# A scan's accumulating DMAs, each issued directly behind its own product, with a marker addition in front

### What does this kernel compute?

```python
def step(h, inps):
    dt_t, B_t, C_t, u_t = inps
    dA = jnp.exp(dt_t[..., None] * A)
    h = h * dA + dt_t[..., None] * B_t[:, None, :] * u_t[..., None]
    y = jnp.einsum('bds,bs->bd', h, C_t)      # sum over the 16 states s
    return (h, y)
...
y = ys.transpose(1, 0, 2) + u * D_param
y = y * jax.nn.silu(z)
return y @ W_out.T
```

### Which lines change?

`may_add` and `add` become one function. Each product is followed by its own waits (for that product, and for the previous addition of the same half), a 128x1 addition that carries these waits, and the DMA. At the border between two groups, the first product of the new group moves behind the first gate. The order of the products themselves stays.

```diff
-                def may_add(g, s, half):
+                def add(g, into, s, half):
                     i = DS * g + s
+                    y, h = into[:, two(half), :], hbuf[s % 2][:, two(half), :]
                     pool.wait_ge(hp_done, 2 * i + 1 + half)
                     if s == 0 and half == 0:
                         pool.wait_ge(skip_ready, g + 1)
                     if s > 0:
                         pool.wait_ge(y_moved[half], 16 * i)
-
-                def add(into, s, half):
-                    y, h = into[:, two(half), :], hbuf[s % 2][:, two(half), :]
+                    pool.tensor_tensor(half_bn[:, half:half + 1], consts[:, 0, 0:1], consts[:, 0, 0:1], ALU.add)
                     pool.dma_start(y, h, accum_op=ALU.add).then_inc(y_moved[half], 16)
 
                 for s in range(DS):
                     half = s % 2
                     if mix and s == 0:
-                        may_add(f, DS - 1, 0)
                         product(f, DS - 1, 1)
-                        add(yacc[1 - par], DS - 1, 0)
-                        may_add(f, DS - 1, 1)
-                        pool.tensor_tensor(half_bn[:, 0:1], consts[:, 0, 0:1], consts[:, 0, 0:1], ALU.add)
-                        add(yacc[1 - par], DS - 1, 1)
-                        if scan:
-                            product(k, 0, 0)
+                        add(f, yacc[1 - par], DS - 1, 1)
                     if mix and s in (0, 1):
                         y, z = yacc[1 - par][:, two(half), :], zs[:, two(half), :]
                         pool.wait_ge(y_moved[half], 16 * DS * (f + 1))
                         pool.wait_ge(zs_ready, DC * f + 2 * half + 2)
                         pool.tensor_tensor(y, y, z, ALU.mult).then_inc(gated, 1)
                     if scan and s > 0:
-                        may_add(k, s - 1, 0)
                         product(k, s - 1, 1)
-                        add(yacc[par], s - 1, 0)
+                        add(k, yacc[par], s - 1, 1)
...
-                    if scan and s > 0:
-                        may_add(k, s - 1, 1)
+                    if scan:
                         product(k, s, 0)
-                        add(yacc[par], s - 1, 1)
-                    elif scan and not mix:
-                        product(k, 0, 0)
+                        add(k, yacc[par], s, 0)
```

### What does the profiler show before the change?

How to read it: one execution, slowest core, us unless ns; L and a number is a source line. 1 busy time by engine, 2 the same in 40 slices (tenths; PEclk the granted TensorE clock), 3 DMA queues, 4 the chain that set the end, 5 groups by cost and what they waited for, 6 DMA issues and landing times.

```text
span 5274.2 us, 54554 instructions
## 1 busy us (share of the span) xinstructions
PE 4201.9 (80%) x13184; PEld 2440.0 (46%) x13184; DVE 4395.6 (83%) x5290; ACT 3565.5 (68%) x6434; POOL 4127.3 (78%) x2776
## 2 busy tenths in 40 slices
PE   3258888888888888888888888888888788888789
PEld 1124444444444454444444444444544454444455
DVE  4888888888888888888888888888888888888861
ACT  4566766777666776666776766777676677676653
POOL 3888788888788888787888787888788888888860
PEclk7669999999999999999999999999999999999999
DMA  4666666666667666666666667666676766666650
GB/s 116 146 146 138 150 144 148 143 141 144 143 143 152 144 137 145 142 146 148 144 137 141 145 147 148 146 136 147 144 150 142 149 141 147 137 149 141 148 118 8
DMA packets 253445, 735.74 MB, mean 139 GB/s; under 512 B 30240, under 2 KB 30512, under 8 KB 252528
## 3 DMA queue, kind: packets, MB, share of 16 engines
q0 software_dynamic: 147456, 536.94, 51.8%
q1 hardware_dynamic: 105584, 194.39, 13.2%
HBM read 176.52 MB, written 17.83 MB: 37 GB/s over the span
## 4 chain that ended last, share of the span: by engine, by line
DMA 36%; issue 20%; POOL 17%; PE 12%; ACT 9%; DVE 6%; POOLq 1%; SPq 0%; DVEq 0%; ACTq 0%
DMA yacc<-hbuf 36%; POOL hbuf L843 10%; PE f_ps L268 4%; DVE hbuf L723 3%; POOL yacc L855 2%; ACT da L481 2%; PE r_ps L310 2%; PE f_ps L302 2%; DVE dtu L699 2%; PE r_ps L321 1%; ACT h L521 1%; POOL ln_scale L828 1%; POOL zs L894 1%; DVE dbu_ps L713 1%; PE r_ps L386 1%
## 5 line engine op out<-in xcount | busy, mean ns | idle before, releaser
L843 POOL TENSOR_TENSOR hbuf<-hbuf,c_s 128x1024 f32<-128x1024 f32 x1024 | 2546.1, 2486 | 598.8 <-DMA yacc<-hbuf 419.9
L723 DVE TENSOR_TENSOR_SCAN hbuf<-da,dbu_ps 128x512 f32<-128x512 f32 x2048 | 2382.1, 1204 | 430.0 <-DMA yacc<-hbuf 417.3
L713 DVE TENSOR_TENSOR dbu_ps<-dtu,b_ps 128x512 f32<-128x512 f32 x2048 | 1309.9, 684 | 88.9 <-PE b_ps L263 60.2
L481 ACT ACTIVATE da<-dt,vec 128x508 f32<-128x508 f32 x2048 | 1343.4, 707 | 44.7 <-DVE hbuf L723 37.5
L521 ACT ACTIVATE h<-f_ps,bn 128x512 f32<-128x512 f32 x1024 | 787.8, 769 | 770.2 <-PE f_ps L268 767.6
L268 PE MATMUL f_ps<-h,w_s 128*128 128x512 f32 x2048 | 1020.2, 636 | 61.0 <-ACT h L521 57.9
L268 PE MATMUL f_ps<-t_t,w_s 128*128 128x512 f32 x2048 | 995.2, 618 | 90.1 <-DVE t_acc L681 89.1
L302 PE MATMUL f_ps<-wo_s,h 128*128 128x256 f32 x4096 | 1034.1, 381 | 0.9 <-ACT h L521 0.9
L855 POOL DMA_DIRECT2D yacc<-hbuf x1024 | 1027.8, 1005 | 4.3 <-issue 3.5
L321 PE MATMUL r_ps<-x_t,w_in_s 128*128 128x512 f32 x1024 | 592.4, 708 | 341.7 <-DVE dtu L699 180.0
L302 PEld LDWEIGHTS f_ps<-wo_s,h 128*128 128x128 f32 x4096 | 740.1, 191 | 204.7 <-issue 124.9
(11 more groups left out here) (88 smaller groups left out, 3710.2 us busy)
## 6 DMA issues: line engine op xcount, KB each, us to landing
yacc<-hbuf POOLq DMA_DIRECT2D x1024, 512.0 KB, 6.1
c_s<-c_hbm SPq DMA_DIRECT2D x512, 256.0 KB, 3.6
x_in<-in_x SPq DMA_DIRECT2D x32, 512.0 KB, 7.2
t_acc<-in_x SPq DMA_DIRECT2D x32, 512.0 KB, 7.2
out_y<-t_acc SPq DMA_DIRECT2D x32, 512.0 KB, 7.0
w_s<-in_w SPq DMA_DIRECT2D x2, 2048.0 KB, 9.9
wo_s<-in_wo SPq DMA_DIRECT2D x1, 2048.0 KB, 16.6
w_in_s<-in_w_in SPq DMA_DIRECT2D x1, 1024.0 KB
```

The source lines that it names most:

```text
L481: ins = act.activation(by_time(da[s % 2][:, d, :], 1), by_time(dt[par][:, d, :], 1), ACT.Exp, scale=a_neg[:, d, s:s + 1])
L713: dve.tensor_tensor(dbu_ps[:, c % 2, :], dtu[par][:, c, :], b_ps[s % 2][:, :], ALU.mult).then_inc(dbu_done, 1)
L723: dve.tensor_tensor_scan(hbuf[s % 2][:, c, :], da[s % 2][:, c, :], dbu_ps[:, c % 2, :], 0.0, ALU.mult, ALU.add).then_inc(scan_done, 1)
L843: pool.tensor_tensor(h, h, c, ALU.mult).then_inc(hp_done, 1)
```

### How fast was the old version?

| what | value |
|---|---|
| time, median of three runs | 5278.6 us |
| the profiled execution's own time | 5276.08 us |
| its span | 5274.2 us |
| VectorE (DVE) busy | 4395.6 us, 83% |
| TensorE (PE) busy | 4201.9 us, 80% |
| GpSimd (POOL) busy | 4127.3 us, 78% |
| ScalarE (ACT) busy | 3565.5 us, 68% |
| products L843 | 1024, mean 2486 ns |
| issues of the accumulating DMA L855 | 1024, mean 1005 ns |
| its median time from issue to landing | 6.1 us |
| its queue q0 | 51.8% of 16 engines' span |
| share of the chain that ended last, DMA `yacc<-hbuf` | 36% |
| share of the same chain, issue | 20% |
| share of the same chain, POOL | 17% |

### Did it help?

Run time stayed within half a per cent, up by 0.44%.

The changed kernel takes 5299.85 us, the median of six runs, against 5276.38 us for the kernel before in the same session. The ratio is 1.0044 with a 95% interval of 1.0031 to 1.0057: slower by 0.4%, where 3% faster was forecast. The time itself lies inside the range that was given, 4980 to 5330 us; it is the direction that came out the other way.

A forecast was written before the change was run, and what follows sets the result against it. A loop over GpSimd and the DMA was taken as the bound. POOL's about 4630 us with markers plus half of roughly 700 us idle gave about 4980 us; coupling of the two engines raised it to 5130 us, range 4980 to 5330 us.

The forecast's parts named there:

- a late issue bounded the kernel before: Products waited for an addition issued one half-step earlier; POOL lost 419.9 us to this and VectorE 417.3 us.
- most of VectorE's would go: Of VectorE's 417.3 us of waits for landings, most should go, as the scan's buffer returns sooner.
- a marker costs 0.51 us and all of them 506 us: On POOL, 992 added markers: gap 0.09 us, itself 0.18 us, 0.24 us until its DMA starts.
- VectorE's other idle, about 460 us, would stay: VectorE, 4395.6 us busy, keeps about 460 us of other idle and could come down to about 4860 us.
- POOL's wait for the norm and half of its other idle time could take in the markers' work: Part of POOL's 271.2 us layer norm idle absorbs added work; half of roughly 700 us remaining idle stays.
- The forecast's sum for POOL: POOL's busy time of 4127.3 us grows to about 4630 us with markers; half its remaining idle makes about 4980 us.
- The way to slower that the prediction named: POOL keeps its order and other waits: 506 us added, only 419.9 us gone, 5365 us; slower overall had chance 0.24.

### Why was the prediction wrong?

**The main cause.** The change gives and takes about the same. It issues each DMA earlier, but makes GpSimd serial: before, a DMA was issued 2.30 us after the start of the product in front of it, while that product was still ending; after, its marker (the 128x1 addition that carries the waits) has to wait for the product's end and, in one of the two halves, looks at the wait for the landing only then, and the DMA starts 3.19 us after the product on the mean. That is 0.89 us in each of 1024 half-steps. How much such a price costs was measured by itself: with the marker and the wait for the product in front, but the DMAs as late as before, the kernel took 5482.5 us, 4.0% more than before. What the earlier issue gives was measured too: with it, and the same single wait on each marker, the kernel took 5299.7 us, a gain of 3.5% of the time before. On VectorE the same shows as 201.3 us less waiting for landings and 206.6 us more waiting for TensorE, which for the most part was held up behind a later GpSimd. The 0.4% that is left is as small as what either of two details moves. With the first product of a group put back ahead of the gate, the ratio to before was 1.0008; with only the order of the marker's two waits turned round it was 0.9958. So the slower outcome is a small remainder of two large terms.

**That a late issue bounded the kernel before: right.** The prediction held that products waited for an addition issued one half-step earlier, and that VectorE waited because its buffers came free late. VectorE's waits for landings fell from 417.3 to 216.0 us, POOL's from 419.9 to 56.7 us, and the DMA's share of the chain from 36% to 9%. The forecast that most of VectorE's would go was too high; about half went.

**That a marker costs 0.51 us and all of them 506 us: the term that was mis-sized.** It was read from the one marker of a group in the kernel before, which stood behind a DMA issue. Behind a product it also ends an overlap: the DMA no longer starts while the product ends. The mean is 0.89 us, worked out from the timelines between 500 and 4500 us. It splits by the runs into 0.16 us for the instruction (a marker without wait), 0.28 us for waiting for the product in front, and 0.45 us for the landing's wait on the same marker and whatever else comes with the earlier issue. Of this last part 0.20 us went when the two waits were turned round, with 50 us of the time. So a wait that has long been met still costs when it is looked at behind a slow one: 777 of the 805 landings looked at had come before the product's end, 4.0 us before it in the median. The price lay in one half of the buffer alone, whose median went from 3.26 to 2.88 us, while the other half stayed at 2.89 and 2.88 us. In part of the rest the marker is held up by VectorE. POOL's timeline of the kernel after shows one:

```profile
2600.69 2.05 POOL L853 TENSOR_TENSOR half_bn<-consts 128x1 f32<-128x1 f32 x1 [0.16 <-POOL hbuf L843]
```

and VectorE's timeline what ran then:

```profile
2599.74 2.95 DVE L768 TENSOR_TENSOR dtu<-dtu,dt 128x2048 f32<-128x2048 f32 x1
```

The marker took 2.05 us instead of its median of 0.193 us and ended at 2602.74, 0.05 us after the VectorE operation (2602.69). The Trainium skill, SBUF — State Buffer, section "SBUF: two separate sides", states that a VectorE operation with two SBUF inputs and a GpSimd operation that reads SBUF take turns on an exclusive port pair, and the loser blocks fully; this row agrees, and both engines lose: the VectorE operation took 2.95 us, where the median of its kind was 2.28 us in the kernel before. Between 500 and 4500 us, 45 of 806 markers took over 0.5 us, and all together 85.8 us more than 0.19 us each. Every one of the 45 ended within 0.15 us of the end of one of two 128x2048 VectorE operations with two inputs, L740 (24) and L768 (21). That is about 0.11 us of the mean of 0.89 us, and markers that did wait for a landing (56.7 us over 1024) make about 0.06 us.

**That VectorE's other idle, about 460 us, would stay: the step that failed in kind.** The sum took VectorE down to about 4860 us by its own waits for landings alone; its idle time came to 889.7 us (5290.0 - 4400.3). POOL also stands, in program order, in the chain of the norms, and a later POOL hands the delay back to VectorE by a detour. The timeline of the kernel after, of all engines, shows it once:

```profile
2536.62 2.13 POOL L853 TENSOR_TENSOR half_bn<-consts 128x1 f32<-128x1 f32 x1
...
2545.04 0.20 POOL L831 TENSOR_TENSOR ln_bias<-ln_tmp,ln_scale 128x4 f32<-128x4 f32 x1
...
2545.28 2.08 ACT L513 ACTIVATE o_n<-t_acc,ln_bias,ln_scale 128x256 f32<-128x256 f32 x4 [3.89 <-POOL ln_bias L831]
...
2547.41 1.11 PE L316 MATMUL r_ps<-ident_s,o_n 128*128 128x128 f32 x4 [8.96 <-ACT o_n L513]
...
2552.49 1.29 DVE L713 TENSOR_TENSOR dbu_ps<-dtu,b_ps 128x512 f32<-128x512 f32 x2 [6.28 <-PE b_ps L263]
```

POOL comes late with the norm's scale and bias, ScalarE waits 3.89 us for them, TensorE waits 8.96 us in program order for ScalarE, and the rows that VectorE needs for its next state (`b_ps`, made at 2550.94) stand behind that transposition: 6.28 us of idle on VectorE. Part of POOL's delay here is a marker that was held for 2.13 us behind VectorE, one product ahead of the norm; between 500 and 4500 us that happened at 24 of 25 executions of L740. At the like place the kernel before had 0.88 us on ScalarE and 5.95 us on TensorE. Over the span, ScalarE's wait there rose from 39.2 to 119.5 us, TensorE's from 192.3 to 270.1 us and VectorE's for `b_ps` from 60.2 to 162.7 us. Of these 162.7 us, 162.0 us stand in 31 waits right behind this transposition, against 33.3 us in 28 waits before.

The experts' part, 238.8 to 342.9 us, comes mostly by the same way through another norm, that of the input of a later group:

```profile
2590.80 2.07 ACT L513 ACTIVATE x_in<-x_in,ln_bias,ln_scale 128x256 f32<-128x256 f32 x4 [5.37 <-POOL ln_bias L831]
...
2599.08 0.75 DVE L681 SCALAR_TENSOR_TENSOR t_acc<-f_ps,wgt,t_acc 128x512 f32<-128x512 f32 x1 [2.50 <-PE f_ps L303]
```

ScalarE waits 5.37 us for POOL's bias, TensorE 5.36 us (at 2593.41) for what ScalarE does behind that, and VectorE for the experts' sums that TensorE makes later still. Over the span, ScalarE's wait there rose from 7.9 to 153.0 us and TensorE's from 19.2 to 156.6 us. VectorE's waits for experts' sums in the stretch from 4 to 14 us after this norm rose from 4.3 to 89.0 us, most of the 104.1 us. The rises in `b_ps` and in the experts' sums are together 206.6 us, which is all of the 201.3 us that VectorE had won. This is read from the traces; no run answered the norms earlier and left the rest as it is.

**That POOL's wait for the norm and half of its other idle time could take in the markers' work: the second step that failed.** The wait for the norm fell from 271.2 to 252.2 us only. By the three norms of a group, the idle time fell from 69.2 to 34.5 us at the second, rose from 192.3 to 208.0 us at the first and stayed at 9.7 us at the third. The forecast's sum for POOL was 4633 us with the markers and half of 700 us idle, about 4980 us. In the kernel after, POOL was busy for 4463.1 us and stood in 224.7 us of gaps in front of markers and DMA issues (168.9 - 56.7 and 112.5), together 4687.8 us, some 55 us more than forecast. It waited 56.7 us for landings, and its other idle time was 545.5 us, 181.5 us less than before (727.0 us) where the forecast had 350 us less. So about 195 of the 310 us between 4980 us and the span of 5290.0 us are idle time that was not taken in. That the norm waits in turn for gates that POOL itself starts, so that its answer moves along with POOL, is argued and was not measured by itself.

**The way to slower that the prediction named, that the markers' time comes on top and the time is 5365 us:** it had the right sign and the right engine, and came 65 us too high; it subtracted POOL's gain in waits and left out VectorE's, and its price of a marker was too low. That the markers' cost reaches the end in part was seen four times. By the mean from product to DMA, 0.16 us more (a marker without a wait in the order of before) brought 105 us, 0.44 us more (the same with a wait for the product in front) 204 us, 0.08 us more (a second marker in the changed kernel) 48 us, and 0.20 us less (its two waits turned round) took 50 us off. That is 0.64, 0.45, 0.6 and 0.24 of the GpSimd time (each times 1024). So added GpSimd time reaches the end in part in both kernels, and nowhere in full.

What stays open: why the compiled program takes the two waits in a different order in the two halves, and why the border's order costs 0.4% (VectorE's waits for `b_ps` and for landings were 162.7 and 216.0 us with it and 158.7 and 211.4 us without, too little of a difference to name it). A DMA that carries the waits itself, without a marker, was not tried.

### What carries over to other kernels?

An instruction that only carries a wait is not as cheap as its duration: count the time from the start of the work in front of it to the start of the work behind it, before and after, since a wait for the instruction just in front also ends an overlap. Put a wait that is met early ahead of the one that comes last. And when an engine that was waiting is given more work, look for what it hands over later in its program order; here the replies of two norms, 0.2 us each and late by some microseconds, went with as much lost on VectorE as the change had won.

### What did the runs show of the hardware?

- A GpSimd instruction that waits for nothing is recorded as started before the one in front has ended, by 0.33 us in the marker shown (2503.60 against 2503.93); one that waits for the product in front started 0.08 us after its end (2.72 us against 2.64 us). The accumulating DMA's issue does the same: 2.31 us after a product that takes 2.35 us (2559.92 against 2557.61).
- The order of two waits on one instruction, both needed, moved the kernel from 0.4% slower to 0.4% faster (1.0044 to 0.9958), with the gap in front of the marker gone in nearly all cases (67.3 us in 416 gaps, against 0.9 us in 2). Nearly all of these gaps lay in one of the two halves (387 of 400 between 500 and 4500 us): its median from product to DMA fell from 3.26 to 2.88 us.
- A second 128x1 addition behind a first added 0.08 us on the mean, since 0.40 us passed between the first and the DMA in any case.
- A 128x1 GpSimd addition ran into a 128x2048 VectorE operation with two inputs and took 2.05 us instead of 0.19 us, ending 0.05 us after it; the VectorE operation took 2.95 us instead of 2.28 us. All 45 additions that took over 0.5 us between 500 and 4500 us ended with such an operation.
